# Decoder layer on one core: other queues and another order for the first loads of cross-attention

### What is the reference?

```python
q = _w8a8_linear(x, wq, bq).reshape(B, N, H, D).transpose(0, 2, 1, 3)   # B 2, N 512, H 16, D 32
k = (cond @ wk.T + bk).reshape(B, L, H, D).transpose(0, 2, 1, 3)        # L 1024
v = (cond @ wv.T + bv).reshape(B, L, H, D).transpose(0, 2, 1, 3)
scores = jnp.einsum('bhnd,bhld->bhnl', q, k) * inv_sqrt_d + mask[:, None]
attn = jax.nn.softmax(scores, axis=-1)
o = jnp.einsum('bhnl,bhld->bhnd', attn, v)
o = o.transpose(0, 2, 1, 3).reshape(B, N, C)
return _w8a8_linear(o, wo, bo)
```

### Which lines change?

The transfer of the second mask half and of the first quad's values is no longer issued by the sync engine at the end of the cross-queries block, but by ScalarE at the start of the cross-attention block. The sync engine asks for the second quad's keys ahead of its wait for the stored queries, and so ahead of that quad's queries. The transfer of the output weights goes from the first group to behind the loads of the second.

```diff
@@ cross_queries_block, sync engine @@
                 for part in range(2):
                     heads = qd[2 * b + oc // 2, part, 4 * (oc % 2):4 * (oc % 2) + 4]
                     sp.dma_start(heads.rearrange("h d t -> (h d) t"), f32(qst(part, i))).then_inc(stored[i % 4], 16)
-            t0.load_mask(sp, 0, 1)
-            t0.load_values(sp, 0, 0)
@@ cross_attention_block, sync engine @@
+            t0.load_keys(sp, 0, 1)
             for stored in t0.stored:
                 sp.wait_ge(stored, t0.all_stored)
 
             t0.load_queries(sp, 0, 1)
-            t0.load_keys(sp, 0, 1)
             t0.load_values(sp, 0, 1)
-            sp.dma_start(k.woT, w8[1]).then_inc(k.s_out_in, 16)
             for it in range(1, GROUPS):
                 load(it)
+                if it == 1:
+                    sp.dma_start(k.woT, w8[1]).then_inc(k.s_out_in, 16)
@@ cross_attention_block, ScalarE @@
+            t0.load_mask(act, 0, 1)
+            t0.load_values(act, 0, 0)
             pipe.slots(act, slot)
```

### What does the profiler show before the change?

The page is one execution under the profiler, slowest core; times in us unless marked ns, Lnnn a source line. Parts: engine busy times, 40 slices in busy tenths (PEclk is TensorE's granted clock), DMA queues, the critical chain, the costliest instruction groups (busy, mean ns, idle before and its releaser), DMA issues. The chain is left out here.

```text
span 999.2 us, 17051 instructions
## 1 busy us (share of the span) xinstructions
PE 915.4 (92%) x5614; PEld 672.2 (67%) x5614; DVE 710.3 (71%) x1607; ACT 588.4 (59%) x1192; POOL 310.2 (31%) x224
## 2 busy tenths in 40 slices
PE   6989777899999999999987678999999999988898
PEld 5867665688888888888866445666666666643444
DVE  3422674689768776877665776888888889757894
ACT  3336341556546554645541666878887888677774
POOL 0023000000000000000000246888978889427740
PEclk9999798999999999999999769999999999989999
DMA  5798761101100100100000999688587741077001
GB/s 177 263 389 314 234 184 53 43 1 54 43 1 23 50 22 0 52 31 0 1 11 0 243 295 240 159 213 189 194 216 190 197 138 55 1 151 145 1 15 71
DMA packets 94292, 116.36 MB, mean 116 GB/s; under 512 B 32672, under 2 KB 61984, under 8 KB 94112
## 3 DMA queue, kind: packets, MB, share of 16 engines
q1 hardware_dynamic: 84640, 82.67, 30.9%
q0 software_dynamic: 9024, 31.99, 9.9%
q10 hardware_dynamic: 576, 1.05, 0.4%
HBM read 83.18 MB, written 26.21 MB: 109 GB/s over the span
## 5 line engine op out<-in xcount | busy, mean ns | idle before, releaser
L1578 DVE CUSTOM_DVE_ANT_0 xprobs<-xscore,mask_half 128x1024 f32<-128x1024 f32 x128 | 155.2, 1215 | 4.8 <-PE xscore L1420 4.6
L1501 ACT ACTIVATE xprobs<-xprobs,xneg_max 128x1024 f32<-128x1024 f32 x128 | 146.3, 1143 | 2.6 <-DVE xneg_max L1578 2.5
L1155 POOL TENSOR_SCALAR norm<-norm,row_inv_scale 128x512 f32<-128x512 f32 x8 | 5.4, 692 | 457.2 <-DVE row_inv_scale L1202 457.2
L1433 PE MATMUL xtrans<-identity,xprobs 128*128 128x128 f32 x1024 | 135.5, 275 | 3.0 <-ACT xprobs L1501 1.2
L1433 PEld LDWEIGHTS xtrans<-identity,xprobs 128*128 128x128 f32 x1024 | 118.9, 142 | 24.9 <-ACT xprobs L1501 7.5
L820 ACT ACTIVATE probsT_hi<-trans_bank 128x128 fp32r<-128x128 f32 (+3 forms) x128 | 55.2, 431 | 117.9 <-PE trans_bank L738 72.9
L1589 DVE COPY xprobsT<-xtrans 128x512 f32<-128x512 f32 x128 | 88.4, 690 | 45.0 <-issue 22.9
L1512 ACT ACTIVATE xprobsT<-xtrans 128x512 f32<-128x512 f32 x128 | 76.4, 597 | 61.3 <-PE xtrans L1433 59.8
L1420 PE MATMUL xscore<-packed_k,packed_q 128*128 128x512 f32 x256 | 98.5, 470 | 11.2 <-PEq L1054 6.4
L810 ACT ACTIVATE probs<-probs,neg_max 128x512 f32<-128x512 f32 (+3 forms) x128 | 71.9, 561 | 44.2 <-DVE neg_max L907 41.3
L1372 POOL TENSOR_SCALAR ffn_weight_rows<-ffn_weight_rows 128x1024 f32<-128x1024 f32 x24 | 87.4, 3642 | 2.2
(11 more groups left out here) (250 smaller groups left out, 2157.8 us busy)
## 6 DMA issues: line engine op xcount, KB each, us to landing
packed_k<-keys_split SPq DMA_DIRECT2D x32, 512.0 KB, 13.9
packed_q<-queries_split SPq DMA_DIRECT2D x28, 256.0 KB, 7.0
keys_split<-key_hi SPq DMA_DIRECT2D x16, 256.0 KB, 4.6
keys_split<-key_lo SPq DMA_DIRECT2D x16, 256.0 KB, 6.0
ctx_rows<-in_wg POOLq DMA_DIRECT2D x8, 512.0 KB, 9.1
ctx_rows<-in_wu POOLq DMA_DIRECT2D x8, 512.0 KB, 7.6
values_scratch<-value_out SPq DMA_DIRECT2D x16, 256.0 KB, 2.3
ctx_rows<-in_wd POOLq DMA_DIRECT2D x8, 512.0 KB, 7.5
```

The source lines that it names most:

```text
L1433: last = nc.tensor.transpose(p_t[hp][:, h2, t * P:t * P + P], S[u % 2][:, (2 * hp + h2) * HT + t, lb * P:lb * P + P], k.ident[:, :])
L1501: nc.scalar.activation(sl, sl, ACT.Exp, bias=nmax[:, u % 2, i:i + 1], scale=-1.0, accum_out=den[:, u % 2, i:i + 1]).then_inc(s["exp"], 1)
L1578: nc.vector.tensor_tensor_reduce(S[u % 2][:, i, :], p_s[i % 2][:, :], mask[UNITS[u][1]][:, i % HT, :], -1.0, BIG, ALU.add, ALU.min, nmax[: ...
```

### What were the times without the change?

| what | value |
|---|---|
| time, median of 3 runs | 997.34 us (993.2 to 998.37) |
| the profiled execution's own time | 1001.24 us |
| its span in the profile | 999.2 us |
| busy share PE / DVE / ACT / POOL | 92% / 71% / 59% / 31% |
| mean granted TensorE clock | 0.969 of full speed |

### Did it help?

Slower: a run takes 0.95% more time than it did.

| kernel | time, median | runs | range |
|---|---|---|---|
| before | 997.86 us | 4 | 993.2 to 999.07 |
| changed | 1007.72 us | 4 | 1004.03 to 1010.43 |

The ratio of changed to before is 1.0095 (95% interval 1.007 to 1.012): the change costs about 10 us, where 4 us of gain were forecast.

A forecast was written before the change was run, and what follows sets the result against it. At cross-attention's start a barrier, TensorE's own work and one transfer set the time. Barrier 1.0, keys' wait 3 and clock 1 sum to 5 us, taken as 4: 993.5 us, range 989.5 to 998.

The forecast's parts named there:

- the bytes needed by then are the same, and the queue was full: At the second head quad's first score: keys asked for first, mask and values beside them, regain 3 of 3.71 us waiting.
- halved rates: Mask half and first values, sharing transfer engines with 2 MB of keys, would stall some 5 us each, giving 1003 us.
- The mask half: Second mask half, there at 588.66 and used at 591.13, could come late beside the keys, stalling some 5 us.
- The barrier: At cross-attention's start, two issues move from the sync engine to behind the barrier, so everything may start about 1.0 us earlier.
- The keys: At the second head quad's first score, TensorE waits 3.71 us for keys alone; asking for them first regains 3 us.
- The clock: Behind the wait for the second quad's keys, granted clock was 0.73 of full speed; without the pause some 1 us returns.
- The gain of 4 us: Whole kernel: a sum of 5 us, taken as 4 since the queries, now last, may keep part of the wait.
- The output weights: Moving their transfer, which nobody waits for there, is worth nothing by itself.

### Why was the prediction wrong?

**The main cause.** The changed kernel is slower, 1007.72 us against 997.86 us, because TensorE waits 12.11 us for the first quad's values, where it had waited 3.71 us for the second quad's keys. These waits differ by 8.4 us, and the profiled stretches of cross-attention by 8.1 us; where the rest of the 9.9 us between the medians goes is not shown. The values lie in memory in pieces of 512 bytes, one packet each. On ScalarE's queue, beside the sync engine's queue full of keys, they got one packet for each packet of up to 4 KB that the keys got: 49 against 49 in one microsecond, 0.03 MB against 0.18 MB. With those 0.5 MB in pieces of 4 KB, and every queue and order as changed, the wait was 1.33 us and the kernel took 997.84 us. The layout alone, on the kernel before, made no difference that can be measured (996.40 us against 996.87).

**Three things together make the stall, and undoing any one removes it.** Small packets for the values: see above, with 1.33 us of the wait left. Another queue for the values: with them back on the sync engine's queue ahead of the keys, the kernel took 997.25 us, and the values moved at up to 588 packets a microsecond. Keys ahead of the wait for the stores: with the keys behind the queries again, the sync engine's queue moved nothing while most of the values passed, at 521 packets a microsecond, and the kernel took 995.87 us. That last run went against the expectation written for it, which had counted on the queue being full.

**Turns by packet.** With two queues at work the transfer engines passed 49 and 49 packets in one microsecond, and with three 29, 29 and 27. In the changed kernel the counts of keys and values differ by at most 2 in every microsecond from 588 to 596. The Trainium skill, page "DMA: Bandwidth & Descriptors", section "Queues, rings and completion order", states that each transfer engine goes round the queues that have work and changes at the end of a packet. The trace agrees with the turns. The Trainium skill takes 9 to 17 descriptors there for a typical packet. A packet counted in this trace is one row of memory (0.22 MB in 430 packets, 512 bytes each), and 49 in a microsecond are some three for each of the 16 engines. Turns of 9 rows or more would hardly give equal counts in every microsecond; here the engines change after fewer.

**The step that failed: "the bytes needed by then are the same, and the queue was full".** From this the prediction took 3 us off the wait for the keys, with mask and values running beside them: it summed bytes on one pipe. From that view, mask and values running beside the keys only change who comes first. It did name the danger, values late beside 2 MB of keys, but sized it by halved rates as 5 us, 1003 us in all (which leaves room for only one of the two stalls of 5 us that it named), and gave a slower kernel a chance of 0.07. Shares go by packets: in one microsecond the values moved 49 packets beside the keys and 521 without them, a tenth, not a half. The sizes were there to be reckoned: 0.5 MB in 512-byte pieces are 1,024 packets, and 3 MB of keys (4 KB) and queries (2 KB) are also 1,024, so one for one the values end with them.

**The mask half.** The prediction feared that the second mask half would be as late as the values. It came in time, there at 586.26 and used at 587.05. Its packets are of 4 KB, and nearly all of them (249 of 256, counted in the microseconds from 578 to 584) passed beside the stores of the queries and GpSimd's transfers, before the keys' turn came in their queue (45 packets with 0.09 MB on it in 583 to 584, so still stores of 2 KB). The fear was not empty: with the values in 4 KB pieces the last of the mask ran beside the keys (20 packets with 0.08 MB in 585 to 586), and it came 1.56 us late.

**The barrier.** The prediction counted 1.0 us for two issues that the sync engine no longer makes ahead of the barrier. That was nearly right: TensorE's wait at the barrier fell from 6.41 to 5.72 us in the changed kernel, and to 5.26 us in the run with the keys put back behind the queries.

**The keys.** That most of the 3.71 us of waiting for the second quad's keys could be regained was right for the wait itself: none is left in the changed kernel, and 1.14 us with the keys behind the queries. What replaced it was mis-sized. With the values repaired by going back to the sync engine, the queries, now last, kept TensorE waiting 4.25 us; the prediction had set 1 us aside for that.

**The clock.** The prediction counted 1 us for a granted clock that would stay up once the pause was gone. In the changed kernel the pause was longer, and the clock behind it no better: 0.68 in 604 to 608, against 0.73 in 610 to 614 before. With the keys back behind the queries, and with the values in 4 KB pieces, TensorE waited 1.14 and 0.37 us at that place and the four microseconds behind ran at 1.00. But so did they with the layout changed on the kernel before, behind a wait of 3.39 us. So it is not shown that the kernel before loses this microsecond in every execution.

**The gain of 4 us.** None of the three repaired kernels shows it in its median: values back on the sync engine's queue 997.25 us, keys behind the queries 995.87 us, values in 4 KB pieces 997.84 us, against 996.87 us. The best of them gains 1.0 us, with an interval that ends at no gain. Part of this is seen: the data of the second quad are complete only at about 606 to 608 in all three, whatever their order, and what is taken from one wait turns up at the next (4.25 us for queries; or, with the 4 KB pieces, 1.56 for the mask, 1.33 for the values and 0.37 for queries). Keys and queries, 3 MB, went at about 0.2 MB in a microsecond with the transfer engines at a share of 1.0 and more (0.20 MB for the keys alone in 588 to 589 of the run with the values put back), which makes some 15 us by an estimate from that rate, in whatever order they are asked for. For the kernel with the keys behind the queries this doesn't suffice: its profile lacks 2.6 us of the keys' wait and 1.2 us of the barrier's, but its median is only 1.0 us lower. Whether the profiled execution of the kernel before, at 1001.24 us one of its longer ones, overstated what there was to win stays open. One run points that way: with the layout alone, and a wait of 3.39 us, its profiled cross-attention from the first score to the last write took 300.1 us, 1.4 us less than the 301.5 of the kernel before, though the wait is only 0.3 us shorter.

**The output weights.** The prediction counted nothing for the later transfer of the output weights, and that fits: no run shows a wait for them. Their move was not tried by itself.

### What carries over to other kernels?

Before moving a transfer to another queue, count its packets, not its bytes: beside a queue of large rows, small rows moved here at one row for one row, and the last of them landed when the other queue had sent as many. Put what is needed first ahead on the same queue, or lay it out in rows as large as those of its neighbours. A wait of the engine that issues transfers is also a gap in its queue; moving an issue ahead of that wait fills the gap, and what had used it silently will be late.

### What did the runs show of the hardware?

- A second queue found no idle transfer engines here. Their share was 1.05 to 1.09 in each ten-microsecond window from 575 to 605 of the changed kernel, and 1.04 to 1.08 in those of the kernel before; in all, 8.96 MB passed there against 8.59 MB, of partly different transfers. The Trainium skill, "DMA: Bandwidth & Descriptors", section "Issuing engines are not separate DMA queues", says that starting transfers from several engines saves only the sequencer's time. The runs agree on the gain, 0.7 to 1.2 us at the barrier, and show a price beside it: 12.11 us of waiting.
- Stores queued earlier on the sync engine's queue were slowed by the same turns. From the end of their issue to the issue of the queries that wait for them it took 6.0 us before (577.76 to 583.77), and 11.6 us in the changed kernel (574.83 to 586.42), with mask and GpSimd's transfers in turn with them (39 packets of the stores, 40 and 43 of the others in 581 to 582, against 231 of the stores' queue alone in 581 to 582 of the kernel before).
- Packets of one size did not cost the same. A 4 KB packet of the mask, which goes into 128 partitions, took 0.16 us (43 packets at 42.8% of 16 engines, 582 to 583 of the changed kernel); one of the keys, whose transfers go into 32 partitions each, took 0.30 us (49 at 93.0%, 588 to 589). That the 32 partitions are the reason was not tried.
